# Rankings of a kept-neuron layer: each pair of blocks is compared in one direction, and the scalar engine adds up rows

## The chip, the cores and the metric

The kernel runs on one Trainium2 chip, on all 8 of its cores at once. A core has five engines with instruction streams of their own: PE (TensorE, the matrix engine; its weight loads are shown apart as PEld), DVE (VectorE), ACT (ScalarE), POOL (GpSimd) and SP (SyncE, which here only issues DMAs). They work in order, each for itself, and wait for one another by semaphores. The metric is the device time of the slowest core in microseconds (us). No core talks to another: the eight cores hold four sequences, two halves each.

## The reference

Two transformer layers run on x of 4 x 512 x 128. The first has a differential attention and a layer that keeps the largest eighth of its neurons, three times over; the second has rotary attention and eight experts with two kept per token. The change concerns the first layer's neuron layer alone:

```python
k_input = max(n_input // 8, 64)
k_process = max(n_process // 8, 32)
k_output = max(n_output // 8, 64)
input_acts = gelu(jnp.einsum('bsd,nd->bsn', x, input_patterns))
input_acts_seq = input_acts.mean(axis=1)
top_input_acts, top_input_idx = jax.lax.top_k(input_acts_seq, k_input)
...
process_acts = gelu(jnp.einsum('bn,pn->bp', input_repr, process_input_weights))
top_process_acts, top_process_idx = jax.lax.top_k(process_acts, k_process)
...
output_acts_seq = gelu(jnp.einsum('bd,od->bo', aggregated_value, output_input_weights))
top_output_acts, top_output_idx = jax.lax.top_k(output_acts_seq, k_output)
```

So there are three selections one after another, of 1024, 512 and 1024 values per sequence (n_input, n_process, n_output), and each needs the one before.

## The kernel before, in words

There is no sort. A value's **rank** is the number of values that beat it, and it is kept if the rank is below k. The class `Ranking` counts this for nt blocks of 128 values (nt is 8, 4 and 8 for the first, second and third ranking). Each ranking has its values twice: as a column (`col`, value m x 128 + p on partition p, column m) and as a row that stands on all partitions (`row`: `M.Rb`, `M.G2`, `M.Rb` again, whose tiles the trace calls turned, o and turned).

`compare` (DVE) writes a mask of 0 and 1 in f16, `M.mask[:, m, :]`: block m's value on each partition against all values of the row. Blocks before m use `is_lt` (L179), blocks behind m use `is_le` (L182), and the own block subtracts and compares with a small triangular constant that settles ties (L185). Each comparison between blocks m and n is thus done twice, once in each direction. `count` (PE) multiplies every 128 x 128 block of the mask with a column of ones (L198) and adds up over m in PSUM: column n then holds how many values beat each value of block n. So one ranking takes nt x nt such one-column products: 64, 16 and 64.

The blocks become known little by little, so `compare` and `count` run in **waves**: the first ranking in three (blocks 0 to 3, 4 and 5, 6 and 7), the third in two halves. A wave (a, b) has a group for every m below b; groups of old m cover the new columns a to b alone. That makes 4 + 6 + 8 = 18 groups in the first ranking, 4 in the second and 4 + 8 = 12 in the third. Ahead of each group PE runs two **filler** matmuls of 128 x 512 on constant data (`warm`, L425 in the first ranking and L823 behind it), and then waits for the group's mask.

Around the three rankings the engines do this, in their program order:

- First ranking, in `layer0_attention`. PE multiplies the tokens with the patterns of block n (L532, L533, L536), ACT applies Gelu with a sum over the tokens (L633, `M.actsum`), POOL puts the sums on a diagonal (L354), PE spreads them over all partitions as a row (L521), and ACT copies rows out of PSUM into `M.Rb` (`take_rows`, L625): blocks 0 to 3 after the sixth Gelu, then 4 and 5, then 6 and 7. Then DVE compares and PE counts.
- `pick` (DVE, L916) waits for the whole count and writes the kept values, zero for the others. POOL's cutting of expert weights into halves (L155, L158, L161; a chunk is three operations) goes on from the first and from the second pick.
- Then PE forms the next layer's product of the kept values (L806, then L812 to add up four partial rows), ACT copies (L870) and applies Gelu (L873), PE transposes the row into columns (L817), DVE copies them (L924), and the second ranking runs. ACT takes an exponential there (L876) and loads the table of Gelu behind it (L878).
- After the second pick PE forms sums (L834), DVE divides (L930 to L932), PE multiplies (L839), ACT applies Gelu to two halves of 512 (L883) and loads the table of Sqrt (L884). For each half, PE transposes the four column pieces (L817), DVE copies them (L937) and compares, and PE counts; the second half's transposes stand behind the first half's counts in PE's order.
- The third pick feeds the last product (L806, L812); normalisation, the second layer's attention and the experts follow, all on the result.

Of the kernel before, what the change touches and what calls it, by code (L numbers as in the profile page):

```python
# [22 lines left out]
P = 128  # L23
# [144 lines left out]
class Ranking:  # L168


    def __init__(self, nt, waves, before, bank):
        self.nt, self.before, self.bank = nt, before, bank
        self.waves = [[(m, a, b) for m in range(a)] + [(m, 0, b) for m in range(a, b)] for a, b in waves]

    def compare(self, nc, M, wave, row, col):
        for m, lo, hi in self.waves[wave]:
            mine, value = M.mask[:, m, :], col[:, m:m + 1]
            if lo < m:
                nc.vector.tensor_scalar(mine[:, lo * P:min(m, hi) * P], row[:, lo * P:min(m, hi) * P], value, None, ALU.is_lt)  # L179
            if m + 1 < hi:  # L180
                first = max(m + 1, lo)
                ins = nc.vector.tensor_scalar(mine[:, first * P:hi * P], row[:, first * P:hi * P], value, None, ALU.is_le)  # L182
            if lo <= m:

                ins = nc.vector.scalar_tensor_tensor(out=mine[:, m * P:(m + 1) * P], in0=row[:, m * P:(m + 1) * P], scalar=value,  # L185
                                                     in1=M.tie[:], op0=ALU.subtract, op1=ALU.is_lt)
            ins.then_inc(M.masked, 1)

    def count(self, pe, M, wave, filler):
        out = M.PS[:, self.bank, 0:self.nt]  # L190
        done = self.before + sum(len(w) for w in self.waves[:wave])
        for i, (m, lo, hi) in enumerate(self.waves[wave]):
            filler()
            pe.wait_ge(M.masked, done + i + 1)
            for n in range(lo, hi):
                first = wave == 0 and i == 0 and n == lo
                last = wave + 1 == len(self.waves) and i + 1 == len(self.waves[wave]) and n + 1 == hi
                mm = pe.matmul(out[:, n:n + 1], M.mask[:, m, n * P:(n + 1) * P], M.ones16[:, 0:1], start=first, stop=last,  # L198
                               skip_group_check=True)
        if wave + 1 == len(self.waves):  # L200
            mm.then_inc(M.counted, 1)
# [6 lines left out]
def layer0_attention(nc, M):  # L208
# [30 lines left out]
    def row_bank(n):  # L239
        return 5 if n in (4, 5) else 4  # L240
# [1511 lines left out]
```

## Time and profile before

| | us |
|---|---|
| median of 3 runs | 258.56 |
| lowest and highest run | 257.83, 260.67 |
| the profiled execution's own time | 256.84 |
| its span on the slowest core (core 4), first to last instruction | 255.2 |
| spans of the eight cores | 251.9 to 255.2 |

On core 4 PE is busy for 209.5 of the span, DVE for 161.5, ACT for 135.9 and POOL for 127.7. These shares are means over stages with different limits: from about 112 to 161 us, where the rankings stand, ACT is busy 13.45 of 49, and PE's busy time is fillers in good part. A row of the timeline gives the start, the duration, the engine and line, what is written and read, and in brackets how long the engine stood idle before it and who ended that. TensorE's clock is granted at one of two levels, 2.4 GHz (1.00) and 1.2 GHz (0.50); the windows show the granted share of a stretch.

### The profile page before, as it was taken

The page shows a single profiled execution, that of the slowest core. Times are in us where ns is not written, and L with a number is a line of the kernel's source. Part 1 is how long each engine was busy: PE and PEld are TensorE (multiplying, and loading weights), DVE is VectorE, ACT ScalarE, POOL GpSimd, SP SyncE. Part 2 cuts the span into 40 slices and gives each one's busy share as a digit, 9 for nine tenths or more (in the row PEclk, how much of TensorE's full clock was granted, in tenths as well). Part 3 has the DMA queues.
Part 4 walks back from the last instruction along what each step waited for, and adds up shares of the span by engine and source line. Part 5 has one row for each costly group of instructions (what it writes and reads, how often), then busy time and mean ns, then how long its engine had stood idle before and what let it go on. Part 6 is the DMA issues. An engine that isn't in the chain of part 4 may idle for free.

```text
span 255.2 us, 4921 instructions; the slowest of 8 cores (251.9 to 255.2 us)
## 1 busy us (share of the span) xinstructions
PE 209.5 (82%) x1443; PEld 110.4 (43%) x1443; DVE 161.5 (63%) x324; ACT 135.9 (53%) x305; POOL 127.7 (50%) x159
## 2 busy tenths in 40 slices
PE   4966698898897798898986779698999888858971
PEld 1422244333343456745532335353233334647971
DVE  0278658898858772733906368444987603399994
ACT  2268389989959932067005030221066774596870
POOL 1037749999989728204046640002076793164660
PEclk9998789999889999999999956999999999999998
DMA  5599801010101599900002220002010000000000
GB/s 129 153 220 254 229 25 44 1 41 1 44 0 41 96 317 237 205 13 1 4 0 57 67 85 0 0 3 93 0 33 12 3 1 3 0 0 3 4 3 21
DMA packets 18170, 15.57 MB, mean 61 GB/s; under 512 B 2880, under 2 KB 15040, under 8 KB 18144
## 3 DMA queue, kind: packets, MB, share of 16 engines
q1 hardware_dynamic: 17664, 14.73, 23.4%
q10 hardware_dynamic: 432, 0.39, 0.5%
q8 instruction: 12, 0.20, 0.3%
q14 instruction: 14, 0.11, 0.2%
q0 software_dynamic: 48, 0.13, 0.1%
HBM read 11.38 MB, written 0.13 MB: 45 GB/s over the span
## 4 chain that ended last, share of the span: by engine, by line
PE 46%; DVE 16%; issue 15%; POOL 9%; ACT 7%; DMA 4%; POOLq 1%; DVEq 1%; SPq 1%; ACTq 0%
PE PS L425 5%; PE PS L823 4%; PE PS L381 4%; PE PS L1152 3%; PE PS L1133 3%; POOL exp_ring L324 3%; DVE turned L1237 3%; PE PS L406 3%; POOL exp_ring L326 2%; PE PS L418 2%; PE PS L394 2%; PE PS L1106 2%; DMA x_transposed<-in_xT 2%; PE PS L198 1%; ACT exp_ring L562 1%
## 5 line engine op out<-in xcount | busy, mean ns | idle before, releaser
L649 DVE TENSOR_REDUCE neg_max<-PS 128x2 f32<-128x1024 f32 x32 | 37.9, 1213 | 3.2 <-PE PS L394 3.0
L326 POOL TENSOR_TENSOR exp_ring<-exp_ring 128x512 f32<-128x512 f32 x21 | 28.3, 1346 | 3.1
L425 PE MATMUL PS<-warm 128*128 128x512 f16 x94 | 26.6, 399 | 1.9 <-DVE warm L672 1.9
L1211 ACT ACTIVATE exp_ring<-PS 128x512 f32<-128x512 f32 x32 | 17.2, 605 | 17.7 <-PE PS L1133 17.5
L406 PE MATMUL PS<-ident,exp_ring 128*128 128x128 f32 x128 | 21.2, 291 | 5.4 <-POOL exp_ring L326 3.0
L1404 POOL TENSOR_TENSOR turned<-exp_ring 128x512 f32<-128x512 f32 x14 | 16.4, 1176 | 16.9 <-ACT exp_ring L1368 14.6
L394 PE MATMUL PS<-k_stack,q_stack 96*128 96x512 f16 x64 | 19.5, 394 | 5.5 <-ACT exp_ring L563 4.3
L562 ACT ACTIVATE exp_ring<-PS,neg_max 128x512 f32<-128x512 f32 x32 | 22.5, 703 | 2.4 <-DVE neg_max L649 2.2
L823 PE MATMUL PS<-warm 128*128 128x512 f16 x79 | 23.6, 424 | 0.0
L406 PEld LDWEIGHTS PS<-ident,exp_ring 128*128 128x128 f32 x128 | 15.3, 149 | 17.9 <-issue 16.6
L1237 DVE TENSOR_REDUCE turned<-PS 128x2 f32<-128x1024 f32 x16 | 18.8, 1221 | 6.7 <-PE PS L1113 6.7
L563 ACT ACTIVATE exp_ring<-PS,neg_max 128x512 f32<-128x512 f32 x32 | 22.6, 706 | 0.0
L265 ACT ACTIVATE turned<-PS 128x512 f32<-128x512 f32 x27 | 16.5, 613 | 11.0 <-PE PS L406 11.0
L161 POOL TENSOR_TENSOR expert_halves<-w_stage,expert_halves 128x512 f16<-128x512 f32 x18 | 21.4, 1190 | 1.9
L324 POOL TENSOR_SCALAR exp_ring<-exp_ring,cc 128x512 f32<-128x512 f32 x21 | 15.0, 713 | 7.0 <-DVE cc L661 7.0
L1339 PE MATMUL PS<-expert_halves,exp_ring 128*128 128x128 f16 x72 | 12.9, 219 | 4.8 <-DVE exp_ring L1471 4.8
L1471 DVE TENSOR_TENSOR exp_ring<-turned,exp_ring 128x512 f16<-128x512 f32 x18 | 15.7, 896 | 0.2 <-DVE turned L1423 0.2
L381 PE MATMUL PS<-x_transposed,Wqk 128*128 128x512 f32 x16 | 11.3, 859 | 5.1 <-DVE o_squared L643 2.2
L198 PEld LDWEIGHTS PS<-ones,turned 128*128 128x128 f16 x144 | 8.7, 101 | 14.7 <-issue 9.4
L394 PEld LDWEIGHTS PS<-k_stack,q_stack 96*128 96x128 f16 x64 | 4.8, 100 | 23.1 <-issue 22.2
L418 PE MATMUL PS<-turned,V 128*64 128x512 f32 x48 | 13.8, 652 | 1.0 <-DVE rms L697 1.0
L1081 POOL TENSOR_SCALAR turned<-qk_parts,q_stack 128x256 f16<-128x256 f16 x16 | 7.4, 479 | 13.8 <-DVE qk_parts L1243 13.8
(232 smaller groups left out, 466.3 us busy)
## 6 DMA issues: line engine op xcount, KB each, us to landing
w_stage<-in_fcT SPq DMA_DIRECT2D x8, 256.0 KB, 3.3
k_stack<-in_piwT SPq DMA_DIRECT2D x1, 2048.0 KB, 10.5
w_stage<-in_prT SPq DMA_DIRECT2D x8, 256.0 KB, 3.6
k_stack<-qk_parts SPq DMA_DIRECT2D x7, 128.0 KB, 2.7
q_stack<-o_squared SPq DMA_DIRECT2D x6, 128.0 KB, 3.2
k_stack<-o_squared SPq DMA_DIRECT2D x6, 128.0 KB, 3.2
q_stack<-qk_parts SPq DMA_DIRECT2D x5, 128.0 KB, 4.6
w_stage<-in_patT SPq DMA_DIRECT2D x2, 256.0 KB, 4.8
```

The costliest lines, as they stand in the source:

```text
L161: nc.gpsimd.tensor_tensor(lo, w, hi, ALU.subtract).then_inc(M.cut, 1)
L324: nc.gpsimd.tensor_scalar(c, c, M.cc[:, n % 8:n % 8 + 1], 1.0, ALU.mult, ALU.mult).then_inc(weighed, 1)
L326: nc.gpsimd.tensor_tensor(a, a, c, ALU.add).then_inc(joined[1], 1)
L381: pe.matmul(PS[:, bank + k, :], M.Wqk[:, g, k, :], M.xT[:], start=True, stop=True).then_inc(qk_ready, 1)
L394: mm = pe.matmul(PS[:, bank + half, :], stack(M.Qs, g, 2 * j + half)[:, qt * P:(qt + 1) * P], stack(M.Ks, g, 2 * j + half), start=True, st ...
L406: mm = pe.transpose(PS[:, 6, kt * P:(kt + 1) * P], M.Pr[:, 2 * n % PRING, kt * P:(kt + 1) * P], M.ident[:])
L425: pe.matmul(PS[:, 7, :], M.warm[:, 0:P], M.warm[:], start=True, stop=True)
L562: nc.scalar.activation(out[0], PS[:, bank, :], ACT.Exp, bias=neg[0], accum_out=M.s1[:, qt, 2 * g + j:2 * g + j + 1])
L563: nc.scalar.activation(out[1], PS[:, bank + 1, :], ACT.Exp, bias=neg[1], accum_out=M.s2[:, n % 8:n % 8 + 1]).then_inc(exp_done, 1)
L649: nc.vector.tensor_reduce(M.nm0[:, n % 4, :], PS[:, bank:bank + 2, :], AX.X, ALU.max, negate=True).then_inc(maxed, 1)
L823: pe.matmul(PS[:, bank, :], M.warm[:, 0:P], M.warm[:], start=True, stop=True)
L1237: nc.vector.tensor_reduce(cols, PS[:, bank:bank + 2, :], AX.X, ALU.max, negate=True).then_inc(freed, 1)
```

## The change

Each pair of blocks is compared once. For block m DVE compares with the earlier blocks 0 to m - 1 (`beats_earlier`) and with the own block (`beats_own`), and with no later one. PE counts columns 0 to m of that mask: 36 of 64 blocks for nt = 8, 10 of 16 for nt = 4. What the missing half would have said is the complement of what is there: of the m x 128 comparisons of a value of block m with earlier blocks, those it did not win it lost. ACT counts them (`add_up`): a copy of 1 - mask over the m x 128 columns into a scratch tile, with the sum over the row in `M.lost[:, m]`. Before the pick DVE adds PE's count and ACT's sum.

There are no waves any more. A ranking has one group per m, so 8, 4 and 8 groups, each with its two fillers ahead. The first ranking's rows are taken out of PSUM two blocks at a time, from the fourth Gelu on, with two PSUM banks in turn; a semaphore `beaten` tells ACT of each comparison with earlier blocks, `summed` tells DVE of ACT's sums. In the third ranking PE transposes both halves ahead of the first count. POOL clears `M.lost` once at the start.

```diff
 class Ranking:
...
-    def __init__(self, nt, waves, before, bank):
+    def __init__(self, i, nt, before, bank):
         self.nt, self.before, self.bank = nt, before, bank
-        self.waves = [[(m, a, b) for m in range(a)] + [(m, 0, b) for m in range(a, b)] for a, b in waves]
...
+        self.before_sums = before - i
+
+    def beats_earlier(self, nc, M, m, row, col):
+        nc.vector.tensor_scalar(M.mask[:, m, 0:m * P], row[:, 0:m * P], col[:, m:m + 1], None, ALU.is_lt).then_inc(M.beaten, 1)
+
+    def beats_own(self, nc, M, m, row, col):
+        own = slice(m * P, (m + 1) * P)
+        nc.vector.scalar_tensor_tensor(out=M.mask[:, m, own], in0=row[:, own], scalar=col[:, m:m + 1], in1=M.tie[:],
+                                       op0=ALU.subtract, op1=ALU.is_lt).then_inc(M.masked, 1)
+
+    def add_up(self, nc, act, M, first, last):
+        if self.before_sums:
+            act.wait_ge(M.summed, self.before_sums)
+        for m in range(first, last):
+            act.wait_ge(M.beaten, self.before_sums + m)
+            nc.scalar.activation(M.unused[m][:, 0:m * P], M.mask[:, m, 0:m * P], ACT.Copy, scale=-1.0, bias=1.0,
+                                 accum_out=M.lost[:, m:m + 1]).then_inc(M.summed, 1)
+
+    def count(self, pe, M, m, filler):
         out = M.PS[:, self.bank, 0:self.nt]
...
+        filler()
+        pe.wait_ge(M.masked, self.before + m + 1)
+        for n in range(m, -1, -1):
+            mm = pe.matmul(out[:, n:n + 1], M.mask[:, m, n * P:(n + 1) * P], M.ones16[:, 0:1], start=(m == 0),
+                           stop=(m + 1 == self.nt and n == 0), skip_group_check=True)
+        if m + 1 == self.nt:
             mm.then_inc(M.counted, 1)
...
     def row_bank(n):
-        return 5 if n in (4, 5) else 4
+        return 4 + n // 2 % 2
...
-        for wave in range(len(M.ranks[0].waves)):
-            M.ranks[0].count(pe, M, wave, lambda: warm(M.fill["compare"]))
+        for m in range(NTI):
+            M.ranks[0].count(pe, M, m, lambda: warm(M.fill["compare"]))
...
-            if n == 5:
-                take_rows(0, 4)
-        take_rows(4, 6)
-        take_rows(6, 8)
+            if n in (3, 5):
+                take_rows(n - 3)
+        take_rows(4)
+        M.ranks[0].add_up(nc, act, M, 1, 3)
+        take_rows(6)
+        M.ranks[0].add_up(nc, act, M, 3, NTI)
...
-        for wave in range(len(M.ranks[0].waves)):
-            dve.wait_ge(M.rows_out, wave + 1)
-            M.ranks[0].compare(nc, M, wave, M.Rb[:], M.actsum)
+        for m in range(NTI):
+            if m:
+                dve.wait_ge(gelu, m + 1)
+                M.ranks[0].beats_earlier(nc, M, m, M.Rb[:], M.actsum)
+            dve.wait_ge(M.rows_out, m // 2 + 1)
+            M.ranks[0].beats_own(nc, M, m, M.Rb[:], M.actsum)
...
             columns(M.Rb, NTO // 2, half * NTO // 2, (7, 0)[half])
-            M.ranks[2].count(pe, M, half, lambda: warm(M.fill["compare"]))
+        for m in range(NTO):
+            M.ranks[2].count(pe, M, m, lambda: warm(M.fill["compare"]))
         kept_product(2, M.opat, D)
...
+        M.ranks[1].add_up(nc, act, M, 1, NTP)
         nc.scalar.activation(M.idle[:, 1:2], M.eps[:], ACT.Gelu)
...
         nc.scalar.activation(M.idle[:, 2:3], M.eps[:], ACT.Sqrt)
+        M.ranks[2].add_up(nc, act, M, 1, NTO)
...
             ranks = M.ranks[i]
+            dve.wait_ge(M.summed, ranks.after_sums)
             dve.wait_ge(counted, i + 1)
-            nc.vector.scalar_tensor_tensor(out=out, in0=PS[:, ranks.bank, 0:ranks.nt], scalar=float(KEEP[i]), in1=values, op0=ALU.is_lt,
+            rank = M.rank[:, 0:ranks.nt]
+            link(nc.vector.tensor_tensor(rank, M.lost[:, 0:ranks.nt], PS[:, ranks.bank, 0:ranks.nt], ALU.add))
+            nc.vector.scalar_tensor_tensor(out=out, in0=rank, scalar=float(KEEP[i]), in1=values, op0=ALU.is_lt,
                                            op1=ALU.mult).then_inc(picked, 1)
...
-        M.ranks = [Ranking(NTI, ((0, 4), (4, 6), (6, 8)), 0, 6)]
-        M.ranks.append(Ranking(NTP, ((0, 4),), M.ranks[0].after, 4))
-        M.ranks.append(Ranking(NTO, ((0, 4), (4, 8)), M.ranks[1].after, 4))
+        M.unused = [M.Pr[:, 2 + m, :].bitcast(F16) for m in range(NTI)]
+        M.ranks = [Ranking(0, NTI, 0, 6)]
+        M.ranks.append(Ranking(1, NTP, M.ranks[0].after, 4))
+        M.ranks.append(Ranking(2, NTO, M.ranks[1].after, 4))
```

PE's order in the third ranking, before: the product for the next values (L839), a filler pair (warm), the four transposes of the first half (ident), and the groups of counts (ones), four columns each; then the transposes and groups of the second half.

```order
L839 MATMUL PS<-q_stack,o 128x512 x2
L823 MATMUL PS<-warm 128x512 x2
L817 MATMUL PS<-ident,turned 128x1 x4
L823 MATMUL PS<-warm 128x512 x2
L198 MATMUL PS<-ones,turned 128x1 x4
```

And after the change, at the same place:

```order
L847 MATMUL PS<-q_stack,o 128x512 x2
L830 MATMUL PS<-warm 128x512 x2
L824 MATMUL PS<-ident,turned 128x1 x8
L830 MATMUL PS<-warm 128x512 x2
L196 MATMUL PS<-ones,turned 128x1
L830 MATMUL PS<-warm 128x512 x2
L196 MATMUL PS<-ones,turned 128x1 x2
```

All eight transposes now stand ahead of the first count, and the groups grow from one column to eight.

ACT's order in the first ranking, before: the Gelus with their sums (exp_ring, actsum) and the copies of rows (turned), up to the copy of the next product.

```order
L633 ACTIVATE exp_ring,actsum<-PS 128x512 x6
L625 ACTIVATE turned<-PS 128x512
L633 ACTIVATE exp_ring,actsum<-PS 128x512 x2
L625 ACTIVATE turned<-PS 128x256 x2
L870 ACTIVATE o<-PS 128x512
```

And after it:

```order
L635 ACTIVATE exp_ring,actsum<-PS 128x512 x4
L627 ACTIVATE turned<-PS 128x256
L635 ACTIVATE exp_ring,actsum<-PS 128x512 x2
L627 ACTIVATE turned<-PS 128x256
L635 ACTIVATE exp_ring,actsum<-PS 128x512 x2
L627 ACTIVATE turned<-PS 128x256
L188 ACTIVATE exp_ring,lost_comparisons<-turned 128x128
L188 ACTIVATE exp_ring,lost_comparisons<-turned 128x256
L627 ACTIVATE turned<-PS 128x256
L188 ACTIVATE exp_ring,lost_comparisons<-turned 128x384
L188 ACTIVATE exp_ring,lost_comparisons<-turned 128x512
```

The passes that add up (L188) stand around the last copy of rows; those of 640, 768 and 896 columns follow, and then the copy of the next product.

## Rows read from the trace of the kernel before

**Rows 1.** The spans of core 4, the slowest, and core 5: us, mean granted clock

```profile
core 4: 255.2 us, clock 0.955
...
core 5: 253.0 us, clock 0.956
```

**Rows 2.** Timeline, DVE, core 4, the three picks: start, duration, us, [idle before <-releaser]

```profile
130.95 0.17 DVE L916 SCALAR_TENSOR_TENSOR kept_columns<-PS,actsum 128x8 f32<-128x8 f32 x1 [3.29 <-PE PS L198]
...
141.34 0.16 DVE L916 SCALAR_TENSOR_TENSOR o<-PS,o 128x4 f32<-128x4 f32 x1 [0.50 <-PE PS L198]
...
160.28 0.17 DVE L916 SCALAR_TENSOR_TENSOR kept_columns<-PS,o 128x8 f32<-128x8 f32 x1 [0.73 <-PE PS L198]
```

**Rows 3.** Timeline, DVE, core 4: comparisons of the first ranking

```profile
118.83 0.42 DVE L182 TENSOR_SCALAR turned<-turned,actsum 128x384 f16<-128x384 f32 x1 [6.28 <-ACT turned L625]
...
126.46 0.34 DVE L185 SCALAR_TENSOR_TENSOR turned<-turned,actsum,q_stack 128x128 f16<-128x128 f32 x1
...
126.72 0.67 DVE L179 TENSOR_SCALAR turned<-turned,actsum 128x896 f16<-128x896 f32 x1
```

**Rows 4.** Timeline, PE, core 4: fillers ahead of count groups, first ranking

```profile
121.32 0.59 PE L425 MATMUL PS<-warm 128*128 128x512 f16 x2
...
123.93 0.59 PE L425 MATMUL PS<-warm 128*128 128x512 f16 x2
...
124.41 0.59 PE L425 MATMUL PS<-warm 128*128 128x512 f16 x2
...
129.43 0.59 PE L425 MATMUL PS<-warm 128*128 128x512 f16 x2
...
130.06 0.59 PE L425 MATMUL PS<-warm 128*128 128x512 f16 x2
```

**Rows 5.** Timeline, core 4, third ranking: column copies, a held comparison, fillers

```profile
147.75 0.16 DVE L937 COPY o<-PS 128x4 f32<-128x4 f32 x1 [3.25 <-PE PS L817]
...
148.58 1.31 DVE L185 SCALAR_TENSOR_TENSOR turned<-turned,o,q_stack 128x128 f16<-128x128 f32 x1
...
151.11 1.01 PE L823 MATMUL PS<-warm 128*128 128x512 f16 x2
...
153.79 0.16 DVE L937 COPY o<-PS 128x4 f32<-128x4 f32 x1 [1.86 <-PE PS L817]
```

**Rows 6.** Windows, core 4: us, busy PE PEld DVE ACT POOL, clock, DMA

```profile
147.00:157.00 10.00, 8.53 (x52) 3.70 (x52) 7.17 (x20) 1.83 (x3) 2.44 (x4) 0.50 0.19 54
```

**Rows 7.** ACT, core 4: groups (busy us, mean ns), then rows of its timeline

```profile
L896 ACT ACTIVATE qk_parts<-o_squared 128x512 f16<-128x512 f32 x1 | 0.6, 630 | 4.5 <-DVE o_squared L968 4.5
...
L896 ACT ACTIVATE qk_parts<-o_squared 128x256 f16<-128x256 f32 x1 | 0.4, 418 | 1.2 <-DVE o_squared L968 1.2
...
L563 ACT ACTIVATION_READ_ACCUMULATOR exp_ring<-PS,neg_max 128x1 f32 x32 | 7.2, 226 | 0.0
...
119.59 0.60 ACT L633 ACTIVATE exp_ring<-PS 128x512 f32<-128x512 f32 x1 [0.18 <-PE PS L536]
...
120.17 0.38 ACT L625 ACTIVATE turned<-PS 128x256 f32<-128x256 f32 x1
...
121.58 0.38 ACT L625 ACTIVATE turned<-PS 128x256 f32<-128x256 f32 x1 [1.03 <-PE PS L521]
```

**Rows 8.** Timeline, DVE, core 4, second ranking: a held comparison of the own block

```profile
137.49 1.31 DVE L185 SCALAR_TENSOR_TENSOR turned<-o,q_stack 128x128 f16<-128x128 f32 x1
```

**Rows 9.** Timeline, DVE, core 5: first pick, first column copy, third pick

```profile
126.99 0.17 DVE L916 SCALAR_TENSOR_TENSOR kept_columns<-PS,actsum 128x8 f32<-128x8 f32 x1 [3.29 <-PE PS L198]
...
146.00 0.16 DVE L937 COPY o<-PS 128x4 f32<-128x4 f32 x1 [5.48 <-PE PS L817]
...
157.95 0.17 DVE L916 SCALAR_TENSOR_TENSOR kept_columns<-PS,o 128x8 f32<-128x8 f32 x1 [1.33 <-PE PS L198]
```

**Rows 10.** Timeline, PE, core 4: the products behind the first pick

```profile
131.27 1.92 PE L806 MATMUL PS<-k_stack,kept_columns 128*32 128x512 f32 x16 [0.43 <-DVE kept_columns L916]
...
134.05 1.10 PE L812 MATMUL PS<-o,q_stack 128*128 128x512 f32 x2 [0.32 <-ACT o L870]
```

More of the change, by code:

```diff
@@ L189, in count @@
-    def count(self, pe, M, wave, filler):
-        out = M.PS[:, self.bank, 0:self.nt]
[L191 to L200, printed above, removed]
+        self.before_sums = before - i
@@ L204, in after, with after_sums @@
     def after(self):
-        return self.before + sum(len(w) for w in self.waves)
+        return self.before + self.nt
+    @property
+    def after_sums(self):
+        return self.before_sums + self.nt - 1
 def layer0_attention(nc, M):
@@ L339, in gpsimd @@
         nc.gpsimd.memset(M.colb[:], 0.0)
+        nc.gpsimd.memset(M.lost[:], 0.0)
         done = 3 * NPAT
@@ L620, in scalar, with take_rows @@
         nc.scalar.activation(M.idle[:, 0:1], M.eps[:], ACT.Gelu)
-        def take_rows(first, last):
-            act.wait_ge(rows, last)
-            cols = slice(first % 4 * P, (last - 1) % 4 * P + P)
-            nc.scalar.activation(M.Rb[:, first * P:last * P], PS[:, row_bank(first), cols], ACT.Copy).then_inc(M.rows_out, 1)
+        def take_rows(first):
+            act.wait_ge(rows, first + 2)
+            nc.scalar.activation(M.Rb[:, first * P:(first + 2) * P], PS[:, row_bank(first), 0:2 * P], ACT.Copy).then_inc(M.rows_out, 1)
         act.wait_ge(x1T, 1)
@@ L829, in tensor @@
         warm(M.fill["process"])
-        M.ranks[1].count(pe, M, 0, lambda: warm(M.fill["compare"]))
+        for m in range(NTP):
+            M.ranks[1].count(pe, M, m, lambda: warm(M.fill["compare"]))
         pe.wait_ge(picked, 2)
@@ L925, in vector @@
         dve.wait_ge(col3, 1)
-        M.ranks[1].compare(nc, M, 0, M.G2[:], M.col2)
+        for m in range(NTP):
+            if m:
+                M.ranks[1].beats_earlier(nc, M, m, M.G2[:], M.col2)
+            M.ranks[1].beats_own(nc, M, m, M.G2[:], M.col2)
         dve.wait_ge(exps, 1)
@@ L938, in vector @@
             dve.wait_ge(col3, half + 2)
-            M.ranks[2].compare(nc, M, half, M.Rb[:], M.col3)
+            for m in range(half * NTO // 2, (half + 1) * NTO // 2):
+                if m:
+                    M.ranks[2].beats_earlier(nc, M, m, M.Rb[:], M.col3)
+                M.ranks[2].beats_own(nc, M, m, M.Rb[:], M.col3)
         pick(2, M.col3[:], M.colb[:, :, 0])
```

22 lines of the change are left out of this document (5 added, 17 removed).

## The prediction

> **What bounds the kernel now.** I read the spans of the cores first, then the timelines of PE, DVE and ACT through the stretch of the three rankings, with what ended each wait, then the windows of the granted clock and the same stretch on other cores. The slowest core is core 4 with a span of 255.2 [rows 1]; the profiled execution took 256.84, so 1.6 lie outside the span. A ranking ends with the DVE operation that I call the pick (L916): everything behind it needs the kept values. On core 4 the picks start at 130.95, 141.34 and 160.28 [rows 2]. In the first ranking the last comparison starts about 127.3 (the 896-column one starts at 126.72 and takes 0.67), but the pick waits 3.3 more for PE's column counts [rows 2, 3]. So **PE bounds the first ranking**: two filler matmuls stand ahead of every group of columns. A group of two columns starts 0.48 behind the one before (123.93 to 124.41), one of eight 0.63 (129.43 to 130.06) [rows 4]; that is 0.43 for the fillers and 0.025 a column. Eighteen groups make 18 x 0.43 + 64 x 0.025 = 9.3. In the third ranking the reader is to see two limits in turn: DVE waits 1.86 for the second half's columns, which stand behind the first half's counts on PE [rows 5], and PE runs at a granted clock of 0.50, 1.2 of 2.4 GHz, from 147 to 157 [rows 6]; then DVE's comparisons are the longest. ACT does nothing for the rankings.
>
> **First ranking, part by part.** PE keeps 8 groups with 36 columns: 8 x 0.43 + 36 x 0.025 = 4.3. The first fillers stand behind the row products, which end no earlier than now, so they start at 121.32 as now; the last group starts at 121.32 + 7 x 0.43 + 28 x 0.025 = 125.0. The pick starts 0.89 after the start of the last group (130.06 to 130.95), so PE would allow it at 125.9.
>
> DVE loses every comparison above the diagonal: 7 of "earlier" blocks and 8 of the own block are left. One of 384 columns takes 0.42, one of 896 takes 0.67, the own block 0.34 [rows 3]; the next starts 0.08 before the end (126.46 + 0.34 against 126.72). On the mean width of 512 that is 0.48 less 0.08, so the fifteen take 7 x 0.40 + 8 x 0.26 = 4.9. They start with the first two rows, which ACT now takes out after the fourth activation and not four rows after the sixth: about 117.2 (estimate) in place of 118.83. With the waits for later rows (the last come from ACT at 121.96, below) the last mask is there at 123.9, a microsecond before PE wants it. The row copy is hidden: ACT does one copy more, some 0.3, before PE's last pattern products end.
>
> ACT gains seven passes with a sum. No row has such a copy with a sum; the nearest are copies from SBUF into f16, 418 ns for 256 columns and 630 for 512 [rows 7], so 206 + 106 x m for m blocks. A sum adds a read of the accumulator, but the next instruction starts 0.58 after a 0.60 activation with one [rows 7], so I take its net price as nothing, the row nearest in kind; 0.25 a pass is the other end (226 ns [rows 7] and the lost overlap). ACT is free at 120.55 (120.17 + 0.38), does m = 1 and 2 by 121.2, and takes rows 7 and 8 at 121.58 as now, until 121.96. Passes 3 to 7 take 0.50 + 0.61 + 0.72 + 0.82 + 0.93 = 3.6: to 125.5. That is level with PE. The new addition and the pick behind it cost 0.3 more (one DVE step of 0.26 and a wait). Pick at 126.2: **4.7 earlier**; 3.7 if a sum costs 0.25.
>
> **Second ranking.** Groups stay four. The first DVE operations are held as now: a comparison of the own block takes 1.31 in place of 0.34, to 138.80 [rows 8], since POOL, whose work starts from the first pick and moves with it, is cutting weights in that time. Behind it stand own, 256, own, 384, own: 1.5, so 140.2 to 140.4. ACT's last pass (0.52) ends near 140.6, the pick starts about 140.95, **0.4 earlier** (0 to 0.6). ACT's table load for the next step now stands behind the passes, so it ends some 2 later; the activation that needs it feeds the column copy at 147.75 [rows 5], more than 4 behind, so it stays hidden and would cost those 2 without that cover.
>
> **Third ranking.** PE transposes all eight column pieces first, so DVE's 1.86 is gone. DVE gets free of POOL at 149.8 as now, behind a comparison that again takes 1.31 (148.58) [rows 5]; behind that stand 7 own (1.8), the comparisons of 256 to 896 columns (2.6), a column copy (0.27): last mask 154.6. ACT trails by its last pass of 0.95: 155.5, which gives a pick at 155.95. PE at half clock needs 0.43 more a group, since two fillers that take 0.59 in full clock take 1.01 [rows 4, 5]: 4.3 + 8 x 0.43 = 7.8 from about 148.1, so a pick at 156.5. I take 156.3, as I can't tell when the clock returns: **4.0 earlier** (3.6 to 4.4).
>
> **The clock.** From the first pick to the first column copy of the third ranking core 4 takes 16.8 (130.95 to 147.75) and core 5 takes 19.0 (126.99 to 146.00) [rows 2, 5, 9]. Four of the eight cores stand as core 5 does, two near 18.1, two at 16.8; the mean is 1.4 above core 4's. Core 4 and core 1 have the long spans and were spared. Everything now comes 4.7 earlier, with 14 groups less on PE (62 columns and 28 fillers), so I give the slowest core the mean: **1.4 later**.
>
> **The sum.** -4.7 - 0.4 - 4.0 + 1.4 = -7.7. By the profiled execution 256.84 becomes 249.1; the median of the runs is 258.56, 1.7 above it, so I predict **250.9**. By itself the forecast reaches from 248.9 (clock as on core 4, the better ends: 4.7 + 0.6 + 4.4) to 252.5 (the full 2.2 and the worse ends: 4.7 + 0 + 3.6). One per cent, 2.6, is about what a measurement of this kernel can tell from no change.
>
> **Rivals.**
> *ACT holds the end.* If the accumulator read is serial, 0.25 a pass, the first pick comes 1.0 later, the second 0.25, the third 0.6: 252.8. For it: every sum of a ranking now ends in one chain on ACT, level with PE already. Against: the 0.58 step [rows 7]. The Trainium skill's page "ScalarE: Activation LUTs" (Rules for kernel authors) tells to leave additions to VectorE, which is faster per element; the rows bear the price out (896 columns take 0.67 on DVE, 0.95 by the estimate for ACT), and by that rule this rival would come.
>
> *The clock falls right behind the first pick.* PE is then idle until the pick, with 20 fillers fewer before it. The products behind the pick, 1.92 and 1.10 [rows 10], double (+3.0), and the stretch to the column copy costs 2.2 in place of 1.4 (+0.8): 254.7. For it: the half-clock stretch [rows 6] follows the one in which PE waits most often. Against: by the sum PE stays back to back from 121.3 to 125.7 and waits no longer for the pick than now. The Trainium skill's page "TensorE: Matmul & The Clock Gate" (Part 1) says that the throttled state is the default and activity releases it. The row of half clock agrees with that; fillers taken out speak for this rival.
>
> *The gain is given back later.* Then half or all of 7.7 returns: 254.7 to 258.6. For it: weights are loaded and cut in the background. Against: core 5 passes the third pick at 157.95, core 4 at 160.28, and both need 95.0 from there (253.0 and 255.2) [rows 1, 2, 9], so nothing of fixed time waits behind.
>
> *Slower: DVE's operations are held by POOL.* One own-block comparison is held 0.97 [rows 8]. The 22 DVE operations of the second and third ranking come in a new order; from the ninth one held on, the gain is gone, and with eleven the time is 250.9 + 10.7 = 261.6. Against: now one in each of the two rankings is held that long [rows 5, 8], and POOL's work of that time ends where DVE resumes at 149.8.
>
> **Chances.** Forecast 0.67, ACT 0.13, clock 0.11, given back 0.06 (half of it faster by 1%), slower 0.03. Range 248.4 to 254.2: it takes in the forecast with half a microsecond of spread below, and ACT's rival, and goes on to just short of the clock's; that, most of the giving back and the slower case stay out, 2 in 10. Faster by over 1%: 0.93; within 1%: 0.04; slower: 0.03.
>
> **What would show it.** First ranking: PE's groups stand back to back, and PE's last count and ACT's last pass end within 1 of each other, 5 before where the count ends now. ACT: an 896-column pass of 0.95 and a step to the next about its length; a step of 1.2 means the first rival. Third ranking: no wait of DVE for the second column copy, and 8.2 to 8.8 from the first of them to the pick. Clock: the product of 1.92 unchanged. Wrong would be: a pick that waits longest for ACT by over 1, that product at 3.8, a rest of other than 95.0, or DVE operations above 1 us in number.

## The result, and the profile after

The changed kernel takes 249.78 us (median of 4 runs, 248.72 to 250.51) against 259.0 for the kernel before on the same chip (257.83 to 260.67). The ratio is 0.963 with a 95% interval of 0.955 to 0.970: faster by 9 us. Executions in which the cores of a die were granted a lower clock than the others are left out of every ratio here and of e9's time; of the change's four it is the one of 250.51. The prediction was 250.9, in a range of 248.4 to 254.2.

The slowest core is now core 6; its span of 248.3 stands against the 255.2 of [rows 1].

```profile
core 6: 248.3 us, clock 0.948
core 7: 245.2 us, clock 0.961
```

Cores reach the rankings at different times in every execution (the subtraction that makes the low half of x, L762 before and L766 now, starts between 106.9 and 114.3 in the traces of this study), and the slowest core is mostly the one that started last. Stages are therefore measured from that subtraction on, on each core by itself. Here are core 6's subtraction, then the addition and the pick of each ranking with the first column copy of the third, which answer to [rows 2]; columns as there.

```profile
113.24 0.69 DVE L766 TENSOR_TENSOR x_halves<-PS,x_halves 128x512 f16<-128x512 f32 x1 [1.24 <-ACT x_halves L630]
...
127.66 0.16 DVE L929 TENSOR_TENSOR rank<-lost_comparisons,PS 128x8 f32<-128x8 f32 x1 [2.58 <-PE PS L196]
127.93 0.17 DVE L930 SCALAR_TENSOR_TENSOR kept_columns<-rank,actsum 128x8 f32<-128x8 f32 x1
...
137.60 0.16 DVE L929 TENSOR_TENSOR rank<-lost_comparisons,PS 128x4 f32<-128x4 f32 x1 [0.62 <-ACT exp_ring L188]
137.87 0.16 DVE L930 SCALAR_TENSOR_TENSOR o<-rank,o 128x4 f32<-128x4 f32 x1
...
146.50 0.16 DVE L954 COPY o<-PS 128x4 f32<-128x4 f32 x1 [5.48 <-PE PS L824]
...
153.19 0.16 DVE L929 TENSOR_TENSOR rank<-lost_comparisons,PS 128x8 f32<-128x8 f32 x1 [1.19 <-PE PS L196]
153.46 0.17 DVE L930 SCALAR_TENSOR_TENSOR kept_columns<-rank,o 128x8 f32<-128x8 f32 x1
```

The differences of such starts, as means over the eight cores, for all kernels of this study:

| | subtraction to pick 1 | pick 1 to pick 2 | pick 2 to column copy | copy to pick 3 | sum | pick 3 to end |
|---|---|---|---|---|---|---|
| before | 19.09 | 10.38 | 7.85 | 11.81 | 49.13 | 94.98 |
| **after** | **14.70** | **9.94** | **8.69** | **7.11** | **40.44** | **94.89** |
| e1, before, one filler | 16.39 | 10.47 | 9.10 | 10.39 | 46.37 | 95.99 |
| e2, one filler in ranking 1 | 14.51 | 10.51 | 8.63 | 7.04 | 40.68 | 94.87 |
| e3, no sums in ranking 1 | 14.70 | 9.93 | 8.79 | 7.00 | 40.42 | 95.20 |
| e4, both | 12.97 | 9.93 | 8.83 | 7.50 | 39.23 | 95.18 |
| e5, clock held | 14.70 | 9.93 | 6.23 | 8.09 | 38.96 | 95.05 |
| e6, clock held, a chunk less | 14.69 | 9.93 | 6.23 | 6.82 | 37.67 | 96.28 |
| e7, transposes late | 14.70 | 9.93 | 8.67 | 8.91 | 42.21 | 95.00 |
| e8, a chunk less | 14.70 | 9.93 | 8.76 | 7.22 | 40.62 | 95.78 |
| e9, POOL out of the way | 14.71 | 9.06 | 6.27 | 7.02 | 37.06 | 94.98 |
| e10, and Exp's table early | 14.70 | 8.72 | 6.25 | 7.38 | 37.05 | 94.87 |
| e11, rows as before | 14.41 | 9.93 | 8.71 | 7.17 | 40.22 | 94.89 |
| e12, before, transposes early | 19.09 | 10.38 | 6.88 | 10.66 | 47.02 | 94.92 |

So 8.7 went out of the stretch, and nothing came back behind it. In the first ranking PE's groups, which answer to [rows 4], and ACT's passes, priced from [rows 7], run side by side on core 6:

```profile
126.78 0.59 PE L428 MATMUL PS<-warm 128*128 128x512 f16 x2
127.21 0.34 PE L196 MATMUL PS<-ones,turned 128*128 128x1 f16 x8
```

```profile
125.43 0.83 ACT L188 ACTIVATE exp_ring<-turned 128x768 f16<-128x768 f16 x1
126.16 0.19 ACT L188 ACTIVATION_READ_ACCUMULATOR exp_ring<-turned 128x1 f32 x1
126.26 0.94 ACT L188 ACTIVATE exp_ring<-turned 128x896 f16<-128x896 f16 x1
127.10 0.19 ACT L188 ACTIVATION_READ_ACCUMULATOR exp_ring<-turned 128x1 f32 x1
```

PE ends at 127.55, ACT at 127.29. The pass of 768 columns takes 0.83 and the next one starts 0.83 behind it, with the read of the accumulator in between. In the second ranking two of DVE's operations are held by POOL, the first two rows below, and ACT comes last (the addition at 137.60 waits for it). The third ranking, against [rows 5], has no bracket at the second column copy, the last row:

```profile
134.06 0.65 DVE L176 TENSOR_SCALAR turned<-o 128x128 f16<-128x128 f32 x1
...
134.88 1.24 DVE L176 TENSOR_SCALAR turned<-o 128x256 f16<-128x256 f32 x1
...
146.77 0.35 DVE L180 SCALAR_TENSOR_TENSOR turned<-turned,o,q_stack 128x128 f16<-128x128 f32 x1
147.04 0.28 DVE L176 TENSOR_SCALAR turned<-turned,o 128x128 f16<-128x128 f32 x1
...
148.61 0.15 DVE L954 COPY o<-PS 128x4 f32<-128x4 f32 x1
```

No operation at 146.77 or behind is held: POOL's last cut (1.15 from 145.10) is over. PE ends last here, as the addition at 153.19 shows (1.19 behind DVE). Its fillers take about 1.0 a pair in four of the eight groups, 0.70 in the fifth and 0.59 in the last three:

```profile
149.50 1.01 PE L830 MATMUL PS<-warm 128*128 128x512 f16 x2
...
150.46 0.70 PE L830 MATMUL PS<-warm 128*128 128x512 f16 x2
...
151.12 0.59 PE L830 MATMUL PS<-warm 128*128 128x512 f16 x2
```

The clock answers to [rows 6]. It is at 0.50 from about 140.4 to 150.7, and the four matmuls of L847 take 3.75, where core 4 of the kernel before and e5, at full clock, show 1.95. First three windows of 2 us (length, busy and count of PE, PEld, DVE, ACT and POOL, the granted clock, DMA share and rate), then PE's rows:

```profile
139.00:141.00 2.00, 1.21 (x9) 0.46 (x7) 1.45 (x3) 0.00 (x0) 1.83 (x3) 0.86 0.00 0
141.00:143.00 2.00, 1.83 (x2) 0.83 (x3) 0.02 (x1) 0.00 (x0) 1.70 (x3) 0.50 0.28 85
...
149.00:151.00 2.00, 2.00 (x14) 0.84 (x13) 2.00 (x6) 1.69 (x7) 0.00 (x0) 0.58 0.00 0
```

```profile
138.18 0.60 PE L842 MATMUL PS<-o,q_stack 128*64 128x1 f32 x8 [0.82 <-DVE o L930]
...
141.16 3.75 PE L847 MATMUL PS<-q_stack,o 64*128 64x512 f32 x4 [0.96 <-DVE o L949]
```

All eight cores show the slow L847 now; before, six showed it in whole or in part. The pause ahead of the sums (0.82 here) was 0.42 before; the one of 0.96 behind them was there already. The products behind the first pick ([rows 10]) still take 1.92 and 1.10.

### The profile page after: what moved, and what is told of

Read it like the earlier page. It is cut to its first block, busy times and chain, and to the rows that moved or that the text cites. A ratio compares the mean times of both kernels' runs of the same rounds, so it can differ in the third digit from the quotient of the medians.

```text
span 248.3 us, 4779 instructions; the slowest of 8 cores (244.4 to 248.3 us)
## 1 busy us (share of the span) xinstructions
PE 203.8 (82%) x1353; PEld 106.4 (43%) x1353; DVE 154.0 (62%) x299; ACT 146.5 (59%) x340; POOL 127.5 (51%) x160
## 4 chain that ended last, share of the span: by engine, by line
PE 41%; DVE 16%; issue 15%; POOL 15%; ACT 5%; DMA 4%; DVEq 1%; SPq 1%; POOLq 0%; ACTq 0%
POOL exp_ring L328 5%; POOL exp_ring L326 5%; PE PS L384 4%; PE PS L1172 3%; PE PS L1153 3%; PE PS L428 3%; DVE turned L1257 3%; PE PS L830 3%; PE PS L421 2%; PE PS L409 2%; PE PS L1126 2%; POOL turned L1424 2%; DMA x_transposed<-in_xT 2%; PE PS L847 2%; DVE neg_max L653 1%
## 5 line engine op out<-in xcount | busy, mean ns | idle before, releaser
L428 PE MATMUL PS<-warm 128*128 128x512 f16 x74 | 22.0, 410 | 1.9 <-DVE warm L676 1.9
L830 PE MATMUL PS<-warm 128*128 128x512 f16 x71 | 19.9, 414 | 0.0
L421 PE MATMUL PS<-turned,V 128*64 128x512 f32 x48 | 14.8, 698 | 1.0 <-DVE rms L701 1.0
L158 POOL TENSOR_SCALAR w_stage<-w_stage 128x512 f32<-128x512 f32 x20 | 12.5, 626 | 2.7 <-POOL expert_halves L155 2.3
```

Of the source, the lines that this page charges most:

```text
L428: pe.matmul(PS[:, 7, :], M.warm[:, 0:P], M.warm[:], start=True, stop=True)
L830: pe.matmul(PS[:, bank, :], M.warm[:, 0:P], M.warm[:], start=True, stop=True)
```

## Experiments

**e1: the fillers alone.** In the kernel before, `compare=2` becomes `compare=1`.

> The kernel before, with one filler matmul (213 ns) ahead of each group of counts instead of two, in all three rankings; nothing else is changed. Asks how much of the gain of 8.2 us (start of the first half subtraction of x to the third pick) is fillers that PE no longer runs, and how much is comparisons and counts that no engine makes any more. Theory: PE alone held the first pick of the kernel before (DVE done 3.29 us earlier), and 18 of its 36 fillers are 18 x 0.213 = 3.8 us, so the first pick comes about 3.0 us earlier and then stands on DVE; the second ranking stays (DVE holds it); in the third the four fillers at half clock that stood ahead of the second column copy go (4 x 0.43 = 1.7), so 1 to 1.7 us come there. Together about -4.5 us, a time of about 254.3: half of the change's gain. Rival, comparisons carry it: under 1.5 us, 257.5 or more. Rival on the clock: with fewer fillers the clock falls ahead of the matrix product of the kept neurons (1.92 and 1.10 us become 3.8 and 2.2) and takes back 2 to 3 us.

Measured 256.15 (ratio 0.991, 0.988 to 0.995): 2.2 us. The first pick comes 2.7 earlier, near the forecast, and there PE waits for DVE's last comparisons (0.44 and 0.28 on core 0). So fewer fillers alone give 2.7 of the first ranking's 4.4, and for more than that DVE has to end earlier, as it does with half the comparisons. The third ranking gives 1.4. But the clock falls in more places: 1.25 more to the column copy, and 1.0 more behind the third pick, whose product runs at half clock on every core. On cores 0 and 3 even the first product does. These are rows of core 0:

```profile
127.84 3.40 PE L806 MATMUL PS<-k_stack,kept_columns 128*32 128x512 f32 x16 [0.43 <-DVE kept_columns L916]
...
158.19 1.08 PE L806 MATMUL PS<-q_stack,kept_columns 128*32 128x128 f32 x16 [0.43 <-DVE kept_columns L916]
```

So 34 fillers fewer without any other change are worth a quarter of the gain. The theory's -4.5 missed, because the rival on the clock came true in size, if mostly in another place than it said.

**e2, e3, e4: who holds the first pick.** The first ranking gets one filler a group (e2), no sum passes (e3), or both (e4).

```diff
-            M.ranks[0].count(pe, M, m, lambda: warm(M.fill["compare"]))
+            M.ranks[0].count(pe, M, m, lambda: warm(1))
```
```diff
-        M.ranks[0].add_up(nc, act, M, 1, 3)
...
-        M.ranks[0].add_up(nc, act, M, 3, NTI)
```

> The changed kernel, with one filler matmul instead of two ahead of each of the eight groups of the first ranking only. Theory: PE's last count (end 127.55 in the changed kernel's trace) and ACT's last accumulator read (127.29) come out level, so ACT takes over: the distance from the first half subtraction of x to the first pick goes from 14.69 to 14.4, and the time stays within 0.4 us of 249.8 (249.4). Rival, PE alone holds the pick: eight fillers of 0.213 us are 1.7 us less, 248.1. Rival on the clock: less work on PE lets the clock fall at the product of the kept neurons, and the time rises by 1 to 3 us, to 251 or more.

> The changed kernel without ACT's seven sum passes in the first ranking (the pick then adds zeros to PE's counts, so the first ranking's result is not the reference's; the later stages run on other numbers, at the same sizes). Two fillers as in the changed kernel. Theory, PE and ACT level: PE holds the pick alone, and the distance from the first half subtraction of x to the first pick goes from 14.69 to 14.4 to 14.7. Rival, ACT is the bound and PE's last groups wait for nothing else: it falls by 1.5 us or more, to 13.2 or less.

> The two edits before together: one filler ahead of each group of the first ranking, and no sum passes of ACT in it (the first ranking's result is then not the reference's). Theory, a tie of PE and ACT, each of which alone gives nothing: together they free the pick down to DVE's last comparison (end 125.08) plus one group of eight counts (about 0.6 us) and the addition, so the distance from the first half subtraction of x to the first pick goes from 14.69 to about 12.8, 1.9 us less. Rival, something else also holds it (the copies of the rows, POOL's diagonals): 14.0 or more.

To the first pick e2 takes 14.51, e3 14.70 and e4 12.97, against 14.70. PE and ACT are level: to free one gives 0.2 or nothing, both together 1.7. With one filler ACT is what the addition waits for, and the price of the missing activity is on the next row: on cores 1, 4, 5 and 7 the products behind the pick run wholly or partly at half clock. These are rows of core 5 in e2.

```profile
123.81 0.16 DVE L929 TENSOR_TENSOR rank<-lost_comparisons,PS 128x8 f32<-128x8 f32 x1 [2.38 <-ACT exp_ring L188]
```

```profile
124.40 3.64 PE L813 MATMUL PS<-k_stack,kept_columns 128*32 128x512 f32 x16 [2.22 <-DVE kept_columns L930]
...
128.90 1.79 PE L819 MATMUL PS<-o,q_stack 128*128 128x512 f32 x2
```

That costs 0.8 to 1.5 from pick to pick there, and e2's time (250.62, ratio 0.968, 0.960 to 0.976) is no better than the change's. Nor is e4's 249.66, from a single run.

**e5, e6, e8: the clock, and POOL's cutting.** e5 adds fillers where PE stood idle; e6 also lets POOL cut one chunk fewer ahead of layer 1, and e8 does that alone.

```diff
+        warm(4)
         pe.wait_ge(picked, 2)
...
-agg=4
+agg=8
```
```diff
-        M.cuts = (3 * 10, 3 * 12, 3 * 15)
+        M.cuts = (3 * 10, 3 * 12, 3 * 14)
```

> The changed kernel with four more filler matmuls ahead of PE's wait for the second pick, and eight instead of four behind the two sums that follow it: they fill the idle 0.82 and 0.96 us that PE shows there. Theory: the clock, which in the changed kernel falls on all eight cores around those idle times, holds through the two products of the kept process neurons (3.75 us at half clock becomes about 1.95), so that from the second pick to the first column copy of the third ranking it takes 6.6 instead of 8.6 us. But DVE then starts its comparisons about 2 us earlier, while POOL still cuts the last chunk (end 146.25), so one comparison is held by 1 us or so, as in the kernel before: from the first column copy to the third pick 8.0 instead of 7.0. Together about -1 us, 248.8. Rival, no collision and the groups of counts run at full clock: the full 2.0 to 2.5 us, 247.4. Rival, the extra fillers hold nothing or delay the sums by their own length: 249.8 or up to 250.6.

> The fillers of the run before, and POOL cuts one chunk fewer between the second pick and layer 1 (two instead of three; the third is cut later, in layer 1's stage). Theory: with the collision of DVE and POOL gone the gain of the held clock stays whole: 6.6 us from the second pick to the first column copy and 7.0 or less from there to the third pick, about -2.2 us, 247.6. Rival, POOL had no part in it: as the run before. Rival, the chunk that is moved is late for the experts or collides in layer 1: what is gained up to the third pick comes back behind it (94.8 us there now), 248.5 or more.

> The changed kernel with POOL cutting one chunk fewer between the second pick and layer 1, and no other edit: the control for the run with the fillers. Theory: at the low clock DVE's comparisons start at 146.77, behind POOL's last piece (end 146.25), so nothing was held and nothing is gained: from the first column copy to the third pick 6.9 to 7.0 us, time as the changed kernel. Rival, POOL holds DVE there all the same: 1 us less.

e5: the clock holds on all eight cores (6.23 to the column copy, spread 0.01), and DVE meets POOL, so that the third ranking takes 8.09. The net is 1.5 us of the stretch; the time, 248.89 (ratio 0.961, 0.957 to 0.965), is not told from the change's 0.963. Behind the copy the clock still falls on six cores, mostly at or behind the third pick (on core 3 the kept product there takes 1.08). Rows of core 1:

```profile
144.96 0.16 DVE L955 COPY o<-PS 128x4 f32<-128x4 f32 x1 [3.07 <-PE PS L824]
145.22 0.73 DVE L180 SCALAR_TENSOR_TENSOR turned<-turned,o,q_stack 128x128 f16<-128x128 f32 x1
...
146.08 1.24 DVE L180 SCALAR_TENSOR_TENSOR turned<-turned,o,q_stack 128x128 f16<-128x128 f32 x1
...
152.78 0.16 DVE L930 TENSOR_TENSOR rank<-lost_comparisons,PS 128x8 f32<-128x8 f32 x1 [1.05 <-ACT exp_ring L188]
```

```profile
145.97 1.20 POOL L161 TENSOR_TENSOR expert_halves<-w_stage,expert_halves 128x512 f16<-128x512 f32 x1
```

Two comparisons of 0.35 take 0.73 and 1.24, 1.27 more. e6 takes POOL away and the third ranking falls by that 1.27 (8.09 to 6.82). e8, at the low clock, gains nothing there (7.22 against 7.11): at the low clock DVE arrives when POOL is done. So what POOL costs depends on the clock. The chunk that moved comes back behind the third pick: e8 needs 0.9 more there on every core (time 250.95, a single run). e6 needs 0.9 on four cores and 1.2 to 2.2 on the other four, where the clock falls at or soon behind the third pick (the kept product there takes 1.08 on core 5). e6's time is 248.12 (0.959, 0.953 to 0.965); the last rival of its expectation was right in kind: of the 2.8 gained up to the third pick 1.4 comes back, and the time lies a little under the 248.5 that it named.

**e7 and e12: the order of the transposes.** e7 undoes it in the changed kernel, e12 does it alone in the kernel before.

```diff
             columns(M.Rb, NTO // 2, half * NTO // 2, (7, 0)[half])
-        for m in range(NTO):
-            M.ranks[2].count(pe, M, m, lambda: warm(M.fill["compare"]))
+            for m in range(half * NTO // 2, (half + 1) * NTO // 2):
+                M.ranks[2].count(pe, M, m, lambda: warm(M.fill["compare"]))
```

> The changed kernel with one part undone: the transposes of the second half of the third ranking's row stand behind the first half's four groups of counts again, as in the kernel before, where DVE waited 1.86 us for the column copy that needs them. Theory: in the changed kernel the second column copy starts at 148.61 with no wait and PE ends the fourth group at about 150.6; the copy moves to about 151, and with four pairs of comparisons behind it (3.3 us) the third pick comes 2.0 to 2.5 us later: from the first column copy to the third pick about 9.2 instead of 6.96 us. Rival, PE's fillers hold the pick anyway and the order of the transposes is worth nothing: 7.5 or less.

> The kernel before with one part of the change alone: the transposes of the second half of the third ranking's row stand ahead of the first half's counts. All 64 blocks are still compared and counted. Together with e7_turn_late (the order undone in the changed kernel, which cost 2.1 us on the cores whose clock returned alike) it makes a square of order and halved comparisons. Theory: in the kernel before PE runs its twelve groups of fillers and counts back to back at the low clock (about 1 us each), so that DVE's wait of 1.86 us for the second column copy is covered by PE, and the early transposes give 0.6 us or less from the first column copy to the third pick (there 11.9 on the cores whose clock falls ahead of the copy). Rival: the wait was the bound, and the full 1.9 us is gained, to 10.1 or less.

e7: the wait of [rows 5] is back, 2.16 on core 0. The third ranking takes 8.91, near the 9.2 of the theory, and the sum is 1.8 longer.

```profile
148.03 0.16 DVE L954 COPY o<-PS 128x4 f32<-128x4 f32 x1 [2.16 <-PE PS L824]
```

e12 missed. On core 5, whose clock falls at the same place as before, the third ranking went from 11.94 to 10.09: 1.85, the rival's number. It isn't DVE's wait alone that goes: PE no longer pauses behind the late transposes, and on that core the clock is back by 153 instead of about 156, so that five groups run at full clock instead of three. The windows of 152 to 154 on core 5, of e12 and of the kernel before:

```profile
152.00:154.00 2.00, 2.00 (x20) 0.97 (x19) 2.00 (x7) 0.00 (x0) 0.00 (x0) 0.77 0.00 0
```

```profile
152.00:154.00 2.00, 2.00 (x13) 0.82 (x12) 2.00 (x6) 0.00 (x0) 0.00 (x0) 0.50 0.00 0
```

The square of sums is 49.13 (before), 47.02 (order), 42.21 (half the comparisons with their sums and the new rows), 40.44 (both): the order gives 2.1 or 1.8, the halving (with the 28 fillers that go with it) 6.9 or 6.6. The order's 2.1 is the less sure of these numbers. In e12 the product L839 ran at full clock on six cores, and in the kernel before on two. The 1.0 that this gives ahead of the copy (7.85 to 6.88) is not the edit's doing, as the edit changes nothing there; and on those six cores the clock falls later and the third ranking takes longer (10.47 to 11.77, on the other two 9.26 and 10.10). So it is not shown to better than about 1 us whether order and halving are independent of each other.

**e9 and e10: POOL where DVE is idle.** To e5 come four fillers behind the third ranking's counts and a new place for the five chunks; e10 also loads Exp's table early.

```diff
+        pool.wait_ge(M.masked, NTI)
+        cutter.steps(M.cuts[0], M.cuts[0] + 3)
         pool.wait_ge(picked, 1)
...
-        cutter.steps(M.cuts[0], M.cuts[1])
-        pool.wait_ge(picked, 2)
+        cutter.steps(M.cuts[0] + 3, M.cuts[1])
+        pool.wait_ge(M.masked, NTI + NTP)
         cutter.steps(M.cuts[1], M.cuts[2])
```
```diff
+        nc.scalar.activation(M.idle[:, 5:6], M.eps[:], ACT.Exp)
         act.wait_ge(top, 1)
```

> The changed kernel with the fillers of e5_hold_clock, four more behind the third ranking's counts, and POOL's five chunks put where DVE compares nothing: one behind the first ranking's last comparison (ahead of the first pick), one behind V's memsets, three behind the second ranking's last comparison. The number of chunks that layer 1 cuts stays. Theory: POOL cost the second ranking 1.3 us on DVE (the 256-column comparison 1.24 us for 0.35, the 128-column one 0.65 for 0.28), but ACT's table load and sums (last pass 136.81) follow close behind, so from the first to the second pick 9.2 instead of 9.94; the clock holds (6.2 us to the first column copy, as in e5), DVE is not held in the third ranking (6.8 us, as in e6_hold_clock_cut), and layer 1 is not burdened (94.9 behind the third pick): from the first half subtraction of x to the third pick 37.0 instead of 40.4, time about 246.5. Rival, the gain is given back in layer 1 whichever chunk moves: 95.8 or more behind the third pick. Rival, the comparisons of the second ranking were not held by POOL: 9.9 from pick to pick.

> The run before, and the table of Exp is loaded right behind the Gelu of the process neurons (by an Exp of one column), while ACT is idle, so that it does not stand ahead of the three sum passes of the second ranking. Theory: with POOL out of the way ACT's table load (1.28 us from 133.76) holds the second pick; without it the passes follow DVE's comparisons and from the first to the second pick it takes 8.7 us instead of 9.2; time 0.5 us below the run before. Rival, DVE and PE hold it: as the run before.

e9: 246.96 (ratio 0.953, 0.949 to 0.958), 37.06 for the stretch where 37.0 was expected, and 94.98 behind it: nothing given back. No comparison of the second ranking is held any more (one of the third still is, by 0.21), and DVE waits longer for ACT than before, as ACT's passes stand behind its table load. With the four fillers behind the counts the clock doesn't fall at the third pick on any core. Core 3 of e9:

```profile
135.41 0.35 DVE L176 TENSOR_SCALAR turned<-o 128x256 f16<-128x256 f32 x1
...
137.61 0.16 DVE L933 TENSOR_TENSOR rank<-lost_comparisons,PS 128x4 f32<-128x4 f32 x1 [1.01 <-ACT exp_ring L188]
```

```profile
134.65 1.28 ACT L887 ACT_TABLE_LOAD   x1 [0.93 <-DVE o L942]
```

e10: 246.2 (ratio 0.950, 0.945 to 0.955). From pick to pick it takes 8.72 as forecast, 0.34 less than e9, but the stretch is no shorter: the third ranking starts that much nearer to POOL's last cut, and its first comparison is held, 0.93 for 0.35 on core 3.

```profile
140.97 0.93 DVE L180 SCALAR_TENSOR_TENSOR turned<-turned,o,q_stack 128x128 f16<-128x128 f32 x1
```

The intervals of e9 and e10 overlap, so the early table is not shown to be worth anything in time. In the stretch both beat the changed kernel by 3.4 us in the mean, and every core of both is at least 3.0 shorter than any core of the change. Both intervals lie below the change's ratio of 0.963, though they reach into its interval.

**e11: the rows as before.** ACT copies four rows behind the sixth Gelu, then two and two; banks and waits are those of the kernel before.

```diff
-            if n in (3, 5):
-                take_rows(n - 3)
-        take_rows(4)
+            if n == 5:
+                take_rows(0, 4)
+        take_rows(4, 6)
```

> The changed kernel with one part undone: ACT copies the rows in three pieces as in the kernel before (four rows behind the sixth Gelu, then two and two), not in four pieces of two. Asks for the 0.3 us by which the first pick came later than forecast (14.69 us behind the first half subtraction of x, not 14.4). Theory: the copies that now stand between the Gelus, and the diagonals that POOL makes while DVE compares, put the last Gelu at 8.04 instead of 7.74 us, and with the three pieces it is 7.74 again and the pick comes at 14.4. Rival, DVE then starts its comparisons later and PE gets its first groups later, so the pick is at 14.7 or more. Time as the changed kernel to 0.5 us in both.

14.41 on every core, 0.28 earlier. DVE starts later than in the changed kernel, yet that doesn't matter, since PE's first fillers stand behind the row products, which wait for the last Gelu. Taking the rows early, meant to give DVE an earlier start, costs the first pick 0.3 us. It does two things that e11 undoes together, and which of them counts is not shown. The copy ahead of the fifth Gelu makes that Gelu start 5.08 behind the subtraction, not 4.82 (core 6 of the change, and core 6 of e11 or core 4 before). And POOL's diagonals fall among DVE's comparisons and take up to 0.62 in place of 0.37.

## Why the prediction came out as it did, point by point

**First ranking: -4.7 forecast, -4.4 measured** (19.09 to 14.70). The groups stand back to back, the last count and the last pass end 0.26 apart, and the accumulator's read is hidden, as the sum had it. The step that failed is "the first fillers stand behind the row products, which end no earlier than now, so they start at 121.32 as now": taking the rows early delayed the last Gelu and with it those fillers, by the 0.28 of e11. "The row copy is hidden" failed with it: either the copy was not hidden, or the comparisons that it lets start early held POOL's diagonals.

**Second ranking: -0.4 forecast, -0.45 measured.** The size came out right, but not for the reason given: "a comparison of the own block takes 1.31" did not happen. Two comparisons with earlier blocks were held instead (0.65 for 0.28, 1.24 for 0.35), together held 1.26. e9 shows what they cost: 0.9 from pick to pick, and ACT's table load covers the rest.

**The clock: +1.4 forecast, +2.2 on core 6 against core 4 of the kernel before.** This term was mis-sized. "I give the slowest core the mean" over cores of which two were spared; in the changed kernel none was. e5 shows why one can speak of a cause: fillers in the two pauses of 0.82 and 0.96 us, and nothing else, hold it up to the copy on all eight cores, and that way gets 2.46 shorter. Which of the two pauses counts was not tested.

**Third ranking: -4.0 forecast, -5.6 on core 6 against core 4** (12.53 to 6.96). The wait for the second copy went, as forecast. The prediction had two paths to this pick, 8.2 from the copy by DVE and ACT and 8.75 by PE, and took 8.55; a step failed in each. One is "DVE gets free of POOL at 149.8 as now, behind a comparison that again takes 1.31": the late clock put DVE behind POOL's cutting, so no operation was held. The other is "PE at half clock needs 0.43 more a group", counted for all eight groups: the clock was back at 150.7, and four groups and a part of the fifth paid it. PE ended last all the same, 6.96 from the copy. In e5, where the clock holds, the forecast's own case arises: held by 1.27, and 8.09 from copy to pick, a little under the 8.2 to 8.8 of the prediction. So the errors in the clock and in the third ranking, +0.8 and -1.6, belong together: they were priced as independent terms and are not.

**The rest: 95.0 forecast, 94.9 measured.** The gain up to the third pick is 8.2 between the two slowest cores and 8.7 in the mean, against 7.7. That the total lies so near is partly luck: 0.3 too much gain in the first ranking and 0.8 too little cost of the clock stand against 1.6 too little gain in the third.

**The rivals.** *ACT holds the end*: not in the first ranking (e3 gives nothing there). The Trainium skill's page "ScalarE: Activation LUTs" (Rules for kernel authors) sends additions to VectorE. Per element the trace agrees with it as far as a comparison can stand for an addition, 896 columns taking 0.94 on ACT and 0.68 on DVE, but DVE stood idle for 2.58 ahead of the addition, and the pick was no later for the sums. At the held clock ACT does come last in the third ranking, where DVE waits 1.05 for it (e5). *The clock falls right behind the first pick*: not in the change, where both products keep 1.92 and 1.10, but e1 and e2 show that it is one filler a group away. *Given back later*: not for this change; e6 and e8 show a stage that does give back, when POOL's work moves into layer 1. *DVE held by POOL*: two comparisons, not nine.

## What to carry to other kernels

When two engines end level, take work from both or from neither: here, up to the first pick, one gave 0.2 us, the other nothing and the pair 1.7. Price a clock term and a contention term together, because a later start can be what avoids the contention; holding the clock was worth 2.5 us on the way to the column copy, of which 1.0 was lost to POOL until POOL's work was moved too. Filler matmuls that look like waste on an idle engine may carry the clock of the next stage, so count them stage by stage and look at the next product's duration after each cut.

## What was not expected of the hardware

A comparison on DVE waits for a POOL operation that is running, by up to 0.96 (1.31 for 0.35), whether it has one large input in SBUF (L176) or two (L180), and even a copy of 64 x 128 from SBUF does: 1.16 at L932 before and 1.13 in e5, 0.22 in e9, where it falls between two POOL operations. A column copy from PSUM is not held: 0.16 in e9 at 144.16 on core 3, while POOL works from 143.68 to 144.84. POOL waits in its turn: on core 6 of the change a diagonal that starts 0.10 behind a comparison takes 0.62 in place of 0.37.

```profile
120.85 0.48 DVE L176 TENSOR_SCALAR turned<-turned,actsum 128x512 f16<-128x512 f32 x1
```

```profile
120.95 0.62 POOL L357 TENSOR_SCALAR turned<-ident,actsum 128x128 f32<-128x128 f32 x1 [0.80 <-ACT exp_ring L635]
```

The Trainium skill's page "SBUF — State Buffer" (Who interferes with whom) has the two engines share one pair of ports as a lock for a whole instruction, where the order of issue decides who waits. The rows agree.

The clock fell behind pauses of less than a microsecond: in the change, with PE idle for 0.82 and 0.96 around the sums, it fell there on all eight cores (on core 4 already at the first pause), and with both filled on none up to the copy. And it doesn't come back in step with the work. In e4 the first pick comes 1.7 earlier than in the change, yet on core 3 the clock returns at 148.4 instead of 147.6, by the windows of 147 to 149 (e4, then the change), so the third ranking there takes 7.85 instead of 6.85. In the mean of the cores the stretch is only 1.2 shorter.

```profile
147.00:149.00 2.00, 2.00 (x24) 1.00 (x23) 0.61 (x2) 1.49 (x4) 0.00 (x0) 0.65 0.00 0
```

```profile
147.00:149.00 2.00, 2.00 (x22) 1.06 (x21) 2.00 (x6) 2.00 (x6) 0.00 (x0) 0.85 0.00 0
```
